# Attention stage behind a selective scan: eight heads of 48 packed into three tiles of 128, quadrants alternated, the output projection moved into the next group

## The edit

The eight heads are packed into three tiles of 128 rows: the fourth tile's two heads of 48 are cut into pieces of 16 that fill the pads behind the other six heads. q and k are computed so, three tiles each, and DMAs then move the pieces to a fourth slot for the scores (`last_heads`, 12 DMAs in a group); the attention's output is packed back by six DMAs (`move_o`), and the projection takes three tiles in place of four. In `scores` and `weigh` the innermost loop now runs over `a`, so that neighbouring matmuls use other quadrants of the array. The projection of a group is done within the next group (`PROJECT_AT`). The groups past the last one are no longer computed. Waits, copies and counters follow. The core of the diff:

```diff
-        wp = sb("wp", [P, NU, NJ, P])
+        wp = sb("wp", [P, NQ, NJ, P])
...
-        for name, like in (("wq", wq), ("wk", wk), ("wv", wv)):
-            split[name] = [ctx.enter_context(nc.sbuf_tensor(f"{name}_{part}", list(like.shape), kind))
+        for name, shape in (("wq", [P, NJ, NQ, P]), ("wk", [P, NJ, NQ, P]), ("wv", [P, NJ, DIM])):
+            split[name] = [ctx.enter_context(nc.sbuf_tensor(f"{name}_{part}", shape, kind))
...
-        QK_AT = ((0, 1), (2, 3), (4,), (5, 6))
-
-        def pairs(eng, body):
-            for half in range(NCH // 2):
-                for r in range(2):
-                    body(half * 2 + r, half, r)
+        QK_AT = ((0, 1), (), (2, 3), (4, 5))
+        PROJECT_AT = ((), (0, 1), (), (), (2,))
+
+
+        D_USES = [("qk", 0, k) for k in range(2 * NQ)]
+        for g in range(NCH + 1):
+            for s in range(NT + 1):
+                D_USES += [("qk", g + 1, k) for k in (QK_AT[s] if s < NT and g + 1 < NCH else ())]
+                D_USES += [("project", g - 1, j) for j in (PROJECT_AT[s] if g > 0 else ())]
+        D_AT = {use: n for n, use in enumerate(D_USES)}
+
+        def d_bank(*use):
+            return p_d[D_AT[use] % 2]
+
...
+            for a in range(2):
+                sp.dma_start(wp[64 * a:64 * a + HD], w_p[64 * a:64 * a + HD, 0:NQ]).then_inc(s_wp, 16)
+                for t in range(NQ):
+                    sp.dma_start(wp[64 * a + HD:64 * a + 64, t],
+                                 w_p[64 * a + 16 * t:64 * a + 16 * t + 16, NQ]).then_inc(s_wp, 16)
+            for r in range(2):
+                sp.dma_start(x1s[:, r], x1[r + 1]).then_inc(s_rl[r], 16)
...
+            def last_heads(g, r, k):
+
+                sp.wait_ge(s_qkc, g * 2 * NQ + k + 1)
+                t, dst = k % NQ, qs if k < NQ else ks
+                for a in range(2):
+                    sp.dma_start(dst[64 * a + 16 * t:64 * a + 16 * t + 16, r, NQ, :],
+                                 dst[64 * a + HD:64 * a + 64, r, t, :]).then_inc(s_qk3[r], 16)
+
+            def move_o(g, r):
+
+                sp.wait_ge(s_oc, g * (2 * NT) + 2 * NT + C_ATT)
+                for t in range(NQ):
+                    for a in range(2):
+                        sp.dma_start(ot[64 * a + HD:64 * a + 64, r, t, :],
+                                     ot[64 * a + 16 * t:64 * a + 16 * t + 16, r, NQ, :]).then_inc(s_od[r], 16)
+
+            def store(g, r):
                 sp.wait_ge(s_pd, g * NJ + NJ + C_ATT)
                 sp.dma_start(out[g], x1s[:, r]).then_inc(s_os[r], 16)
 
-            pairs(sp, body)
...
+            def body(g, r):
+                if g + 2 < NCH:
+                    sp.wait_ge(s_xlo, g * NJ + NJ)
+                    sp.dma_start(xn[:, r], x1[g + 3]).then_inc(s_xl[r], 16)
+                if g >= 2:
+                    sp.wait_ge(s_os[r], g // 2 * 16)
+                    sp.dma_start(x1s[:, r], x1[g + 1]).then_inc(s_rl[r], 16)
+                if g + 1 < NCH:
+                    for k in range(2 * NQ):
+                        last_heads(g + 1, 1 - r, k)
+                if g > 0:
+                    store(g - 1, 1 - r)
+                move_o(g, r)
+
...
+            for w in (wq, wk):
+                for a in range(2):
+                    for t in range(NQ):
+                        nc.scalar.activation(w[:, :, t, 64 * a + HD:64 * a + 64],
+                                             w[:, :, NQ, 64 * a + 16 * t:64 * a + 16 * t + 16],
+                                             ACT.Copy).then_inc(s_pack, 1)
...
-                dve.wait_ge(s_pm, g * NJ + C_ATT)
+                dve.wait_ge(s_pm, (g - 1) * NJ + C_ATT)
                 for a in range(2):
-                    v = p_o[a][64 * a:64 * a + 64, :].rearrange("p (u t) -> p u t", t=P)
-                    nc.vector.tensor_copy(ot[64 * a:64 * a + 64, r, :, s * P:(s + 1) * P], v).then_inc(s_oc, 1)
-
...
+                    if g > 0:
+                        for j in PROJECT_AT[s]:
+                            add(g - 1, 1 - r, j)
...
+                if g + 2 < NCH:
+                    upper_bits(g + 2, r)
+                if g > 0:
+                    for j in PROJECT_AT[NT]:
+                        add(g - 1, 1 - r, j)
                 copy_o(g, r, NT - 1)
-                copy_v(g + 1, 0)
-                for j in range(NJ):
-                    add(g, half, r, j)
-
-            pairs(dve, body)
+                if g + 1 < NCH:
+                    copy_v(g + 1, 0)
...
+            def bank_free(*use):
+
+                n = D_AT[use]
+                if n >= 2:
+                    kind, g, k = D_USES[n - 2]
+                    if kind == "qk":
+                        pe.wait_ge(s_qkc, g * 2 * NQ + k + 1)
+                    else:
+                        pe.wait_ge(s_pd, g * NJ + k + 1 + C_ATT)
...
-                pe.wait_ge(s_qkc, g * 8 + 8)
+                if s == 0:
+                    pe.wait_ge(s_qkc, g * 2 * NQ + 2 * NQ)
+                    pe.wait_ge(s_qk3[r], (g // 2 + 1) * (4 * NQ) * 16)
                 pe.wait_ge(s_dv, w * 7 - 3 + C_ATT)
 
                 nc.tensor.matmul(p_s[0][:, 0:1], ident[:], ident[:, 0:1], start=True, stop=True)
-                for a in range(2):
-                    for uu in range(NU):
-                        for c in range(2):
+                for uu in range(NU):
+                    for c in range(2):
+                        for a in range(2):
...
-                for a in range(2):
-                    for uu in range(NU):
-                        for c in range(2):
+                for uu in range(NU):
+                    for c in range(2):
+                        for a in range(2):
...
+                    pe.wait_ge(s_od[r], (g // 2 + 1) * (2 * NQ) * 16)
+                bank_free("project", g, j)
+                for t in range(NQ):
+                    last = nc.tensor.matmul(d_bank("project", g, j)[:], wp[:, t, j, :], ot[:, r, t, :],
+                                            start=t == 0, stop=t == NQ - 1)
...
+                    fill = [lambda k=k: project_qk(g + 1, 1 - r, k) for k in (QK_AT[s] if g + 1 < NCH else ())]
+                    fill += [lambda j=j: project(g - 1, 1 - r, j) for j in (PROJECT_AT[s] if g > 0 else ())]
+                    for n, step in enumerate(fill):
+                        step()
+                        if s and n == 0:
+                            weigh(g, s - 1)
+                    if s and not fill:
                         weigh(g, s - 1)
-                    for k in rest:
-                        project_qk(g + 1, 1 - r, k)
                 turn(g, NT - 1)
-                project_qk(g + 1, 1 - r, 7)
+                if g > 0:
+                    for j in PROJECT_AT[NT]:
+                        project(g - 1, 1 - r, j)
                 weigh(g, NT - 1)
-                values(g + 1, 1 - r, 0)
-                for j in range(NJ):
-                    project(g, r, j)
-
-            pairs(pe, body)
+                if g + 1 < NCH:
+                    values(g + 1, 1 - r, 0)
+
...
```

More of the change, by code:

```diff
@@ L1024, in attention_layer @@
         s_w = sem("a_weights")
+        s_wp = sem("a_proj_weights")
+        s_pack = sem("a_heads_packed")
         s_zero = sem("a_zeroed")
@@ L1045, in attention_layer @@
         s_ptc = sem("a_turned_copied")
+        s_qk3 = [sem("a_last_heads0"), sem("a_last_heads1")]
+        s_od = [sem("a_pv_moved0"), sem("a_pv_moved1")]
         s_om = sem("a_pv")
@@ L1060, in _, with groups @@
+        D_AT = {use: n for n, use in enumerate(D_USES)}
+        def d_bank(*use):
+            return p_d[D_AT[use] % 2]
+        def groups(body):
+            for g in range(NCH):
+                body(g, g % 2)
         @block.sync
         def _(sp):
-            for dst, src in ((wq, w_q), (wk, w_k), (wv, w_v), (wp, w_p), (pb, proj_b)):
+            for dst, src in ((wq, w_q), (wk, w_k), (wv, w_v), (pb, proj_b)):
                 sp.dma_start(dst[:], src).then_inc(s_w, 16)
-            for s in s_os:
-                sp.sem_inc(s, C_ATT)
@@ L1079, in body @@
+            def store(g, r):
                 sp.wait_ge(s_pd, g * NJ + NJ + C_ATT)
                 sp.dma_start(out[g], x1s[:, r]).then_inc(s_os[r], 16)
-            pairs(sp, body)
+            for k in range(2 * NQ):
+                last_heads(0, 0, k)
+            def body(g, r):
[6 more added lines that the diff above has]
+                if g + 1 < NCH:
+                    for k in range(2 * NQ):
+                        last_heads(g + 1, 1 - r, k)
+                if g > 0:
+                    store(g - 1, 1 - r)
+                move_o(g, r)
@@ L1083, in _ @@
+            groups(body)
+            store(NCH - 1, 1)
             for r in range(2):
-                sp.wait_ge(s_os[r], NCH // 2 * 16 + C_ATT)
-                sp.wait_ge(s_xl[r], (NCH // 2 + 1) * 16)
-            sp.wait_ge(s_rl[0], (NCH // 2 + 1) * 16)
+                sp.wait_ge(s_os[r], NCH // 2 * 16)
         @block.scalar
@@ L1090, in _, with scale @@
```

(126 more changed lines are left out.)

## What the kernel has to compute

```python
t = gn(x).reshape(B, C, N).transpose(0, 2, 1)            # B=4, N=4096, C=384
qkv = (t @ qkv_w.T).reshape(B, N, 3, 8, 48)              # 8 heads of 48
q, k, v = windows_of_64_tokens(qkv)                      # (B, 8, 64, 64, 48)
attn = softmax(q @ k.T * 48 ** -0.5)                     # 64 x 64 in each window
out = (attn @ v).reshape(B, N, 384) @ proj_w.T + proj_b
x = x + out.transpose(0, 2, 1).reshape(B, C, H, W)
```

## Where the time went without the edit

| | before |
|---|---|
| median time | 7223.69 us (7222.52 to 7225.2, 3 runs) |
| profiled execution: its time / its span | 7221.84 us / 7220.1 us |
| TensorE busy in the span | 6351.0 us (88%) |
| attention stage | about 5590 us to the end, the last nine of the page's 40 slices |
| busy tenths in those slices | TensorE 9, VectorE 4 to 5, ScalarE 3, GpSimd 0 to 1 |
| granted TensorE clock in 6400 to 7000 us | 1.00 of full speed |
| DMA in those slices | busy 1 tenth, 37 to 54 GB/s |
| a 256 KB load from the spilled tensors, issue to landing | 2.7 to 4.1 us (median, page) |

### One profiled run, no edit

One profiled execution on the slowest core, in us unless ns is written; L12 is line 12 of the kernel. 1 busy time (PEld: TensorE's weight loads), 2 busy tenths in 40 slices (PEclk: granted clock), 3 DMA queues, 4 the chain that ended last, 5 costly groups with the idle time before them and its releaser, 6 DMA issues. The chain is left out here.

```text
span 7220.1 us, 100523 instructions
## 1 busy us (share of the span) xinstructions
PE 6351.0 (88%) x33755; PEld 4044.7 (56%) x33755; DVE 6148.8 (85%) x7739; ACT 4768.3 (66%) x8833; POOL 5357.4 (74%) x4339
## 2 busy tenths in 40 slices
PE   4888888888888888888888888888887999999999
PEld 2455555555554555555555555455554777777777
DVE  4999999999999999999999999999997454444544
ACT  2777777777777777777777777877776333333333
POOL 0999999999999999999999999999997100000000
PEclk9999999999999999999999999999998999999999
DMA  4322222222222332222222222333223111111111
GB/s 188 138 108 97 97 101 97 98 101 97 103 97 107 120 125 97 97 101 97 97 103 97 103 97 96 111 129 114 97 95 129 37 48 54 40 54 53 41 54 45
DMA packets 159530, 678.72 MB, mean 94 GB/s; under 512 B 19052, under 2 KB 19180, under 8 KB 124964
## 3 DMA queue, kind: packets, MB, share of 16 engines
q1 hardware_dynamic: 159012, 672.29, 24.5%
HBM read 515.13 MB, written 157.09 MB: 93 GB/s over the span
## 5 line engine op out<-in xcount | busy, mean ns | idle before, releaser
L774 POOL TENSOR_TENSOR dbx<-u,bb 128x512 f32<-128x512 f32 x3072 | 3822.5, 1275 | 29.8 <-DVE p_da L673 14.7
L673 DVE TENSOR_TENSOR_SCAN p_da<-p_da,state_v,dbx 128x512 f32<-128x512 f32 x2112 | 2627.2, 1278 | 54.5 <-ACT p_da L548 54.5
L548 ACT ACTIVATE p_da<-dt,neg_a 128x512 f32<-128x512 f32 x3076 | 2076.1, 687 | 82.7 <-DVE h L680 6.9
L898 PEld LDWEIGHTS p_yt<-ident,hc_v 128*128 128x128 f32 x8448 | 1109.1, 151 | 1135.8 <-issue 842.6
L898 PE MATMUL p_yt<-ident,hc_v 128*128 128x128 f32 x8448 | 1380.2, 293 | 161.9 <-DVE hc_v L689 161.6
L689 DVE TENSOR_TENSOR hc_v<-cc,p_da 128x512 f32<-128x512 f32 x2112 | 1400.7, 671 | 0.0
L680 DVE TENSOR_TENSOR_SCAN h<-p_da,state_g,dbx 128x512 f32<-128x512 f32 x960 | 1222.4, 1273 | 103.3 <-ACT p_da L548 103.2
L783 POOL TENSOR_TENSOR hc_g<-h,cc 128x512 f32<-128x512 f32 x960 | 1221.8, 1273 | 112.7 <-DVE h L680 112.7
L839 PE MATMUL p_g<-xs,win 128*128 128x512 f32 x2376 | 1208.1, 603 | 73.4 <-ACT zt L500 36.2
L1259 POOL TENSOR_TENSOR x_low<-axn,x_upper 128x512 fp32r<-128x512 f32 x102 | 135.6, 1357 | 1471.8 <-DVE x_upper L1221 1471.8
L554 ACT ACTIVATE state_v<-p_da 128x1 f32<-128x1 f32 x2112 | 350.8, 166 | 914.3 <-DVE hc_v L689 901.5
(11 more groups left out here) (151 smaller groups left out, 8208.8 us busy)
## 6 DMA issues: line engine op xcount, KB each, us to landing
bb<-bc_spill SPq DMA_DIRECT2D x132, 1024.0 KB, 10.4
cc<-bc_spill SPq DMA_DIRECT2D x132, 1024.0 KB, 10.1
xc_spill<-xc SPq DMA_DIRECT2D x99, 512.0 KB, 2.6
z_spill<-zt SPq DMA_DIRECT2D x99, 512.0 KB, 3.9
xj<-xc_spill SPq DMA_DIRECT2D x193, 256.0 KB, 4.1
zj<-z_spill SPq DMA_DIRECT2D x192, 256.0 KB, 2.7
xs<-in_x SPq DMA_DIRECT2D x34, 768.0 KB, 5.7
axn<-x SPq DMA_DIRECT2D x34, 768.0 KB, 5.9
```

The lines of the kernel that those rows point to most:

```text
L548: nc.scalar.activation(p_da[n % RD][:], dt[:, d % 2, :], ACT.Exp, scale=neg_a[:, d, n:n + 1])\
L673: nc.vector.tensor_tensor_scan(psum, psum, dbx[:, n % RB, :], state_v[:, d, k:k + 1], ALU.mult, ALU.add).then_inc(s_scan, 1)
L774: nc.gpsimd.tensor_tensor(dbx[:, n % RB, :], u[:, d % 2, :], bb[:, n, :], ALU.mult)\
L898: last = nc.tensor.matmul(p_yt[d % 2][:, b * P:(b + 1) * P], product[:, b * P:(b + 1) * P], ident[:], start=False, stop=n == NS - 1, is_tr ...
```

## Measured

The edit saved 5.0% of the run time.

| | before | after |
|---|---|---|
| median time | 7223.69 us, 7224.44 beside the changed kernel | 6864.0 us (6863.25 to 6865.4) |
| ratio | 1 | 0.9501 (95% interval 0.9485 to 0.9518) |
| span of the profiled execution | 7220.1 us | 6861.5 us |
| one group in the attention stage | 49.8 us | 38.5 us |
| TensorE's waits for the softmax, per group | 1.33 us | 0.92 us |

A forecast was written before the change was run, and what follows sets the result against it. TensorE was taken to bound the attention stage. Per group 4.3 + 2.6 + 3.6 + 0.4 - 0.5 = 10.4 us, over 31 groups 322 us, so 7224 - 322 gives 6902 us, range 6860 to 6995.

The forecast's parts named there:

- TensorE bounds the stage, and what it no longer does comes off the time: Attention stage: TensorE waits only 27.2 of 1000 us, always for the softmax, so work removed from it shortens the time.
- Two q and k tiles less, 4.3 us, and six records less in the projection, 2.6 us: 6.9 us: Each group: two of eight q and k tiles go, 2.17 us each; the projection falls from 24 records (10.47 us) to 18.
- The product with v gains 3.6 us a group by alternating quadrants: Product with v, one quadrant for 16 records: overlap of disjoint quadrants saves four times 0.9 us a group.
- The scores should stay as they are: Scores in each group: they already alternate between column halves, 0.97 us for 32 records, so no gain was counted.
- The 0.4 us of softmax wait behind the slice with one tile goes: Softmax wait in each group: about 0.4 of 1.36 us should go, since that slice gets two filler tiles.
- The moves stay hidden, with 0.5 us a group allowed for misses: 18 small DMAs per group on SyncE's queue: output needs about 5.5 us behind 10 us of TensorE work; 0.5 us allowed.
- The ends are about even: Last group: it loses its filler and must then project, but an extra group's q, k and v go: about even.
- The case without overlap of quadrants: Product with v: if quadrants don't overlap, its 3.6 us a group stay and the time is near 7013 us.
- The feared case: Scores and projection wait over 11 us a group for late moves, about 7250 us; slower overall was given 0.02.

## Afterwards

### Why the prediction was right, and which step of it missed

The kernel became 360 us faster (7224.4 to 6864.0 us); 6902 us were forecast, with a range from 6860 to 6995. **The main cause is that TensorE, which bounds the attention stage, has less to do in each group of 512 tokens: a group takes 38.5 us instead of 49.8, 10.9 us less of matmuls and 0.4 us less of waiting.** The parts, by undoing them one at a time in the changed kernel: without the packing 7067 us (203 us lost), with both loop orders back 7000 us (136 us lost). Another way through the same change: the orders alone, put into the kernel before, give 114 us; the new place of the projection and no extra group 42 us more; the packing the last 203 us. The packing has its worth only with the new place: with the projection back at the end of its own group, and packing and orders kept, the kernel took 7152 us, more than the 7109 us with the orders alone.

- *TensorE bounds the stage, and what it no longer does comes off the time.* Right. It waits 0.92 us of 38.5 in a group, and the packing and the orders, each undone, cost about what their matmuls cost: 203 us where 31 groups of 6.6 us make 205, and 136 us where 128 slices (four to a group) of 1.02 us make 131. The 50.0 us that the forecast read for a group were 49.8, since it had counted whole groups in a window; the sum does not use them.
- *Two q and k tiles less, 4.3 us, and six records less in the projection, 2.6 us: 6.9 us.* Right, a little high; without the packing a group took 45.16 us in place of 38.5, 6.6 us more.
- *The product with v gains 3.6 us a group by alternating quadrants.* The mechanism is right, the size somewhat high: 1.82 us a slice became 1.08, so 3.0 us. Half the cost was expected as for the scores of before (28 ns a record of 64 columns); it came to 34 ns. The Trainium skill, "TensorEngine Tiling (Array Packing)", section Theoretical Speedup, gives up to 2x where the small dimension is at most 64; the trace agrees, with 57 ns a record in one quadrant and 34 in two for this product.
- *The scores should stay as they are.* **This is the step that failed.** They went from 0.91 to 0.63 us a slice, 1.1 us a group. The forecast knew only "alternating or not", and saw that the scores alternated already, between two quadrants in a run. The new order goes round all four. With the round cut back to two at a time, row halves still alternating, the scores took 0.90 us and the kernel 6899 us, just as with the old order (6900 us). The page "TensorE: Matmul & The Clock Gate" of the Trainium skill, section The mechanism, states that a weight load overlaps running matmuls only when their row groups differ. The cost in the runs shows no such preference: alternating row halves alone (0.90 us) costs the same as alternating column halves alone (0.91 us).
- *The 0.4 us of softmax wait behind the slice with one tile goes.* Right: 1.33 us a group (the forecast read 1.36) became 0.92, and only the wait of 0.92 is left.
- *The moves stay hidden, with 0.5 us a group allowed for misses.* Right in 31 of the 32 groups, where nothing of the allowance was used and 2.5 us are to spare. The output's moves need 5.6 us, near the 5.5 forecast, by two errors that cancel, which is luck: 0.34 us of issue for one, taken from a store, was half of the 0.7 us that a move took, and 3 us to land were 2.0. In the last group, whose projection has nothing to hide in, TensorE stands idle for 6.6 us, and then its 18 records take 10.4 us, 4 us of them at a granted clock of 0.50; at full clock they would take about 7.9 us (an estimate, from 10.46 us for 24 records in the kernel before, less 6 of 0.43).
- *The ends are about even.* Not quite. The two profiled executions lie 358.6 us apart, and 31 groups of 11.3 us make 350. The stage's first matmul starts at 5597.55 us instead of 5600.30, 2.75 us earlier, where packing the weights had been expected to cost a few us; the other 5.5 us lie in the first and last groups, in spite of the wait in the last. Why the stage starts earlier is only in part shown: TensorE idles 24.8 to 24.9 us before it in the three kernels with three tiles that were looked at, 25.8 us with four tiles put back and 27.5 us before, so about 1 us goes with the number of tiles to be split.

So of the 38 us of error, 28 are the 0.9 us by which a group gained more than the 10.4 forecast: 1.1 (scores) - 0.6 (product with v) - 0.3 (packing) + 0.5 (allowance), and 0.2 that no run assigns. Some 8 us lie at the ends, and 2 are the difference between medians and profiled executions. The case without overlap of quadrants, put at 7013 us, is close to what the kernel gave with both orders back, 7000 us. The feared case, moves that land on the path, is real, but in all groups save the last it was avoided by the place of the projection: with it back in its own group TensorE waited 4.83 us a group for the moves, and the kernel took 7152 us.

### What to carry to other kernels

Where small matmuls use a quarter of TensorE's array, count how many different quadrants follow one another, not only whether neighbours differ: for the scores here, a loop order that goes round all four beat one that goes back and forth between two, and cost nothing to write. Filling padded tiles pays what TensorE no longer computes, if the moves it needs have other TensorE work in front of their reader; look for that work first, and remember that the last group has none. A long wait also costs clock: behind idle stretches of 4.83 and 6.61 us the granted clock was 0.57 and 0.50, while waits of 0.9 us left it at 1.00. An order of loops that shortens the work between two waits should be tried together with more filler, or part of its gain ends in the wait.

### What the runs showed of the hardware

- Float32 records of 64 moving columns cost 57 ns in one quadrant (1.82 us for 32), 28 ns in two quadrants that share rows or share columns (0.91 and 0.90 us for 32), 34 ns in two that share neither (1.08 us), and 20 ns when all four take turns (0.63 us). The 57 and 34 ns are the product with v, the 28 and 20 ns the scores, with operands of 48 rows; a score in one quadrant was not run. Why the pair that shares nothing is the slower of the pairs was not tried.
- A 32 KB move from SBUF to SBUF held SyncE's queue 0.6 to 0.7 us (4.20 and 3.67 us for six), about twice the 0.34 us of a 768 KB store; loads of 768 KB took 0.43 and 0.58 us. The moves of the output and of k landed in 2.0 and 1.9 us (medians), those of q in 4.8: the four issued right behind two 768 KB loads took about 5 us, the two issued later 2.0.
- After TensorE had stood idle for 4.83 us the granted clock was 0.57 over the next 4 us of full work, which made 18 records take 9.5 us instead of 7.7. After 6.61 us of idling in the last group of the changed kernel it was 0.50; there it had stood at 0.73 in the 5 us before 6840 already.
